# First cross attention of an eight-layer kernel: per-head 24-row score products, some row maxima through ScalarE copies and fp16 folds, and turns cut short for batches that do not exist

### What does this kernel compute?

```python
H = 16                                   # heads of 8 features
q = (layernorm(x) @ Wq)  -> (B, 16, 256, 8)
k = (ctx @ Wk)           -> (B, 16, 512, 8)
v = (ctx @ Wv)           -> (B, 16, 512, 8)
q = _layernorm(q, gq, bq); k = _layernorm(k, gk, bk)
scores = jnp.einsum('bhqd,bhkd->bhqk', q, k) * scale
attn = jax.nn.softmax(scores, axis=-1)
out = jnp.einsum('bhqk,bhkd->bhqd', attn, v)
x = x + out.reshape(B, Sq, D) @ Wo
```

### What was edited?

The queries of a head are read from its own 24 (or, with the maximum, 25) partitions, with the keys of the same partitions, and QT0 and QT1 lose their zero-padded copies: one VectorE copy fills each, where there were four and two on VectorE and two on ScalarE. Of the 32 score tiles of a turn the second one of each of the first 12 heads is copied by ScalarE to SBUF as fp16; VectorE folds four of them at a time by three elementwise maxima (512 to 256, 128 and 64 columns) and one reduce. In the very first preparation all tiles are still reduced directly. The last two turns are written out after the loop: the seventh prepares nothing, the eighth prepares nothing and makes no score tiles. Semaphore counts of later layers shift accordingly.

```diff
@@ -397,8 +398,9 @@
         KA = sb("l0_KA", [P, KT, H0, SLOT], F16, at=l0)
 
 
-        QT0 = sb("l0_QT0", [P, 4, H0 // 4, SQ], F16, at=l0)
-        QT1 = sb("l0_QT1", [P, 4, H0 // 4, SQ], F16, at=l0)
+        QT0 = sb("l0_QT0", [P, H0 // 4, SQ], F16, at=l0)
+        QT1 = sb("l0_QT1", [P, H0 // 4, SQ], F16, at=l0)
+        SM = sb("l0_SM", [P, 2, 4, SK], F16, at=l0)
         KTT = sb("l0_KT", [P, 2, H0 // 4, SK], F16, at=l0)
         V0 = sb("l0_V", [P, 2, KT, H0, SLOT], at=l0)
         PT0 = sb("l0_PT", [P, 8, KT, SQ], at=l0)
@@ -411,15 +413,18 @@
 
         AT_CONTEXT, AT_TOKENS, AT_KV, AT_Q = 0, 1, (2, 3), 4
         STEPS0 = 19
-        L0_OWN = 2 * STEPS0 + B * (STEPS0 + 1)
-
-        MAX_DIVIDE, MAX_ADD = 4, 10
+        L0_OWN = 2 * STEPS0 + (B - 2) * (STEPS0 + 1) + 2
+        COPIED = 12
+        DIRECT, GROUPS = NS0 - COPIED, COPIED // 4
+
+        def copied(n):
+            return n % 2 == 1 and n // 2 < COPIED
+
+        def reduced(n):
+            return sum(not copied(m) for m in range(n + 1))
+
+        MAX_DIVIDE, MAX_ADD = 2, 6
         H_SELECT, H_FLIP, H_PROJECT = 0, 2, 4
-
-        def slots_with_maxima(r, copy):
-
-            at = slice(SLOT * r, SLOT * r + NEGMAX + 1)
-            return copy(QT1[at, r], bk(2).bitcast(F16)[at].rearrange("p (g q) -> p g q", q=SQ))
 
         def l0_gpsimd(pool):
 
@@ -453,18 +458,18 @@
             for u in range(2):
                 pool.memset(V0[:, u, :, :, HD0:HD0 + 1], 1.0).then_inc(S["l0_init"], 1)
             values(1, 0)
-            pool.memset(QT0[:], 0.0).then_inc(S["l0_init"], 1)
             tokens(2)
-            pool.memset(QT1[:], 0.0).then_inc(S["l0_init"], 1)
             context(1, 2)
             setup2_gpsimd(pool)
-            with pool.Fori(0, B // 2) as i:
+            with pool.Fori(0, B // 2 - 1) as i:
                 for u in range(2):
                     b = 2 * i + u
                     tokens(b + 3)
                     pool.wait_ge(S["l0_ST"], b * H0 + 1)
                     values(b + 2, 1 - u)
-                    context((b + 2) % B, b + 3)
+                    context(b + 2, b + 3)
+            pool.wait_ge(S["l0_ST"], (B - 2) * H0 + 1)
+            values(B, 1)
 
         def l0_vector(dve):
             def tokens(own, batch, turn):
@@ -475,9 +480,7 @@
             def queries(turn):
 
                 dve.wait_ge(S["l0_slotT"], turn)
-                for r in range(4):
-                    at = slice(SLOT * r, SLOT * r + NEGMAX)
-                    dve.tensor_copy(QT0[at, r], bk(7).bitcast(F16)[at].rearrange("p (g q) -> p g q", q=SQ)).then_inc(S["l0_QT0"], 1)
+                dve.tensor_copy(QT0[:], bk(7).bitcast(F16).rearrange("p (g q) -> p g q", q=SQ)).then_inc(S["l0_QT0"], 1)
 
             def operands(own, turn, u, between):
 
@@ -513,19 +516,36 @@
                 dve.tensor_tensor(QA[:, u, :, :, 2 * HD0:3 * HD0], q, QA[:, u, :, :, 0:HD0], ALU.subtract)
                 dve.tensor_tensor(KA[:, :, :, HD0:2 * HD0], k, KA[:, :, :, 0:HD0], ALU.subtract).then_inc(S["l0_slots"], 1)
 
-            def maxima(turn, u, tiles):
-
-                for n in tiles:
-                    dve.wait_ge(S["l0_S"], (turn - 1) * NS0 + n + 1)
-                    dve.tensor_reduce(QA[:, u, n % QT, n // QT, NEGMAX:NEGMAX + 1], bk(4 + n % 2), AX.X, ALU.max,
-                                      negate=True).then_inc(S["l0_max"], 1)
+            def maximum(turn, u, n):
+
+                dve.wait_ge(S["l0_S"], (turn - 1) * NS0 + n + 1)
+                dve.tensor_reduce(QA[:, u, n % QT, n // QT, NEGMAX:NEGMAX + 1], bk(4 + n % 2), AX.X, ALU.max,
+                                  negate=True).then_inc(S["l0_max"], 1)
+
+            def group_maxima(b, v, g):
+
+                done = (GROUPS * b + g) * 3
+                t = SM[:, (GROUPS * v + g) % 2]
+                dve.wait_ge(S["l0_cp"], COPIED * b + 4 * g + 4)
+                for k, n in enumerate((SK // 2, SK // 4, SK // 8)):
+                    dve.tensor_tensor(t[:, :, 0:n], t[:, :, 0:n], t[:, :, n:2 * n], ALU.max).then_inc(S["l0_fold"], 1)
+                    dve.wait_ge(S["l0_fold"], done + k + 1)
+                dve.tensor_reduce(QA[:, 1 - v, 1, 4 * g:4 * g + 4, NEGMAX:NEGMAX + 1], t[:, :, 0:SK // 8], AX.X, ALU.max,
+                                  negate=True).then_inc(S["l0_group"], 1)
+
+            def maxima_of(b, v):
+
+                for h in range(H0):
+                    for n in (2 * h, 2 * h + 1):
+                        if not copied(n):
+                            yield lambda n=n: maximum(b + 2, 1 - v, n)
+                    if h % 4 == 3 and h < COPIED:
+                        yield lambda g=h // 4: group_maxima(b, v, g)
 
             def with_maxima(turn):
 
                 dve.wait_ge(S["l0_maxT"], turn)
-                for r in range(2, 4):
-                    ins = slots_with_maxima(r, lambda to, at: dve.tensor_copy(to, at))
-                ins.then_inc(S["l0_QT1b"], 1)
+                dve.tensor_copy(QT1[:], bk(2).bitcast(F16).rearrange("p (g q) -> p g q", q=SQ)).then_inc(S["l0_QT1"], 1)
 
             def divide(own, b):
 
@@ -540,23 +560,29 @@
                 x = X[:, bass.ds(QT * b, QT), :]
                 dve.tensor_tensor(x, bk(6)[:, SQ:].rearrange("p (t d) -> p t d", d=D), x, ALU.add).then_inc(S["x"], 1)
 
-            def turn(own, b, u, first=False):
-                tiles = iter(range(NS0))
+            def turn(own, b, u, first=False, prepare=True, score=True):
+                todo = iter(maxima_of(b, u) if score else ())
+                calls = itertools.count()
 
                 def some(n):
-                    maxima(b + 2, 1 - u, [next(tiles) for _ in range(n)])
-
-                tokens(own, (b + 2) % B, b + 3)
+                    for one in itertools.islice(todo, n):
+                        one()
+
+                if prepare:
+                    tokens(own, b + 2, b + 3)
                 some(MAX_DIVIDE)
                 if not first:
                     divide(own, b - 1)
                 some(MAX_ADD - MAX_DIVIDE)
                 if not first:
                     add(b - 1)
-                operands(own, b + 3, u, lambda: some(1))
-                maxima(b + 2, 1 - u, tiles)
-                with_maxima(b + 2)
-                queries(b + 3)
+                if prepare:
+                    operands(own, b + 3, u, lambda: some(1 if next(calls) % 6 != 5 else 0))
+                some(NS0)
+                if score:
+                    with_maxima(b + 2)
+                if prepare:
+                    queries(b + 3)
 
             own = Tally(S["dve"], 2 * STEPS0)
             own.at(0)
@@ -564,7 +590,6 @@
             weights0_vector(dve)
             dve.wait_ge(S["l0_init"], 3)
             operands(own, 1, 0, lambda: None)
-            dve.wait_ge(S["l0_init"], 7)
             queries(1)
             dve.wait_ge(S["loaded_rest"], 16 * len(loads_rest))
             tokens(own, 1, 2)
@@ -572,8 +597,8 @@
             wmean_vector(dve)
             operands(own, 2, 1, lambda: None)
             own.end()
-            maxima(1, 0, range(NS0))
-            dve.wait_ge(S["l0_init"], 8)
+            for n in range(NS0):
+                maximum(1, 0, n)
             with_maxima(1)
             queries(2)
             own = Tally(S["dve"], 2 * STEPS0 + 1, 2 * STEPS0)
@@ -582,13 +607,15 @@
                 turn(own, u, u, first=(u == 0))
             own.end()
             own = Tally(S["dve"], 2 * (STEPS0 + 1), 2 * STEPS0 - 1)
-            with dve.Fori(1, B // 2) as i:
+            with dve.Fori(1, B // 2 - 1) as i:
                 own.at(i)
                 for u in range(2):
                     turn(own, 2 * i + u, u)
             own.end()
-            own = Tally(S["dve"], 1, L0_OWN - 1)
+            own = Tally(S["dve"], 3, L0_OWN - 3)
             own.at(0)
+            turn(own, B - 2, 0, prepare=False)
+            turn(own, B - 1, 1, prepare=False, score=False)
             divide(own, B - 1)
             add(B - 1)
             dve.wait_ge(S["x"], B)
@@ -617,42 +644,45 @@
                 act.activation(qk[:, 0:QT, :], q, ACT.Copy).then_inc(S["l0_vt"], 1)
                 act.activation(sq[:, 0:QT, :], q, ACT.Square).then_inc(S["l0_qk"], 1)
 
-            def with_maxima(turn):
-
-                act.wait_ge(S["l0_maxT"], turn)
-                for r in range(2):
-                    slots_with_maxima(r, lambda to, at: act.activation(to, at, ACT.Copy)).then_inc(S["l0_QT1"], 1)
+            def copy_scores(b, u, h):
+
+                if h % 4 == 0 and not (isinstance(b, int) and GROUPS * b + h // 4 < 2):
+                    act.wait_ge(S["l0_group"], GROUPS * b + h // 4 - 1)
+                act.wait_ge(S["l0_S"], (b + 1) * NS0 + 2 * h + 2)
+                act.activation(SM[:, (GROUPS * u + h // 4) % 2, h % 4, :], bk(5), ACT.Copy).then_inc(S["l0_cp"], 1)
 
             def heads_out(b):
 
                 act.wait_ge(S["l0_otT"], b + 1)
```

(148 more changed lines are left out.)

1 line of the change is left out of this document (removed).

### What did one profiled run look like?

How to read it: one execution, slowest core, us unless ns; L and a number is a source line. 1 busy time by engine, 2 the same in 40 slices (tenths; PEclk the granted TensorE clock), 3 DMA queues, 4 the chain that set the end, 5 groups by cost and what they waited for, 6 DMA issues and landing times.

```text
span 1723.5 us, 24906 instructions
## 1 busy us (share of the span) xinstructions
PE 1330.5 (77%) x8064; PEld 857.6 (50%) x8064; DVE 1326.4 (77%) x2727; ACT 646.2 (37%) x1071; POOL 230.4 (13%) x243
## 2 busy tenths in 40 slices
PE   2577888787436369999999569999989999976670
PEld 1244545444225234444444327677667677664560
DVE  6888888887878769999989788767857867854547
ACT  1156665654223233333333214433433433423440
POOL 3600000000012100000000121021111111201530
PEclk9689999998557669999999679999999999988895
DMA  6000000000000000000000000000000000000200
GB/s 185 1 1 1 2 1 0 0 0 0 0 0 0 9 10 18 20 21 18 23 18 14 1 0 1 2 0 0 0 1 1 1 0 0 0 1 0 74 24 24
DMA packets 24527, 20.42 MB, mean 12 GB/s; under 512 B 3054, under 2 KB 20763, under 8 KB 24475
## 3 DMA queue, kind: packets, MB, share of 16 engines
q1 hardware_dynamic: 24474, 19.74, 3.8%
HBM read 18.65 MB, written 1.05 MB: 11 GB/s over the span
## 4 chain that ended last, share of the span: by engine, by line
PE 55%; DVE 21%; issue 15%; ACT 5%; POOL 2%; DVEq 0%; SPq 0%; DMA 0%; POOLq 0%; ACTq 0%
PE psum L1852 10%; PE psum L1420 6%; PE psum L1403 3%; PE psum L1405 3%; PE psum L1404 3%; DVE l_QA L520 3%; PE psum L1797 2%; PE psum L1833 2%; PE psum L1834 2%; PE psum L1786 2%; PE psum L1810 2%; PE psum L1787 2%; PE psum L1408 2%; POOL rstd L377 2%; DVE st L362 1%
## 5 line engine op out<-in xcount | busy, mean ns | idle before, releaser
L377 POOL TENSOR_TENSOR rstd<-ve,mhalf 128x2 f32<-128x2 f32 (+3 forms) x58 | 55.6, 959 | 1409.9 <-DVE ve L368 1409.9
L520 DVE TENSOR_REDUCE l_QA<-psum 128x1 f16<-128x512 f32 x288 | 190.7, 687 | 35.8 <-PE psum L753 35.5
L1740 ACT ACTIVATE l_PT<-psum 128x512 f32<-128x512 f32 x192 | 112.0, 596 | 189.5 <-PE psum L1834 188.4
L1852 PEld LDWEIGHTS psum<-l_V,l_PT 128*128 128x128 f32 x1536 | 176.5, 192 | 7.8 <-issue 3.8
L1852 PE MATMUL psum<-l_V,l_PT 128*128 128x65 f32 x1536 | 177.7, 273 | 0.0
L636 ACT ACTIVATE l_PT<-psum 128x1024 f32<-128x1024 f32 x128 | 131.6, 1028 | 91.5 <-PE psum L811 90.9
L753 PE MATMUL psum<-l_KT,l_QT 128*128 128x512 f16 x288 | 113.9, 398 | 56.5 <-DVE l_QA L520 49.9
L1455 ACT ACTIVATE e_fg<-psum,eb1T 128x512 f32<-128x512 f32 x128 | 88.0, 687 | 171.1 <-PE psum L1405 171.1
L1637 DVE TENSOR_REDUCE l_nm<-psum 128x1 f32<-128x768 f32 x144 | 130.2, 950 | 26.8 <-PE psum L1811 24.5
L1420 PE MATMUL psum<-e_a,e_wT 128*128 128x512 f32 x258 | 131.6, 591 | 0.0
L1484 DVE TENSOR_SCALAR e_l<-psum,eb1T 128x512 f32<-128x512 f32 x128 | 96.1, 751 | 27.7 <-PE psum L1405 26.0
(11 more groups left out here) (398 smaller groups left out, 2640.1 us busy)
## 6 DMA issues: line engine op xcount, KB each, us to landing
e_wn<-in_L_ffn_w SPq DMA_DIRECT2D x33, 128.0 KB, 2.0
l_m<-in_mask_Bx1xSxS_if SPq DMA_DIRECT2D x8, 512.0 KB, 3.3
e_wn<-in_L_ffn_w SPq DMA_DIRECT2D x33, 64.0 KB, 1.8
padb<-in_mask_BxS_ik SPq DMA_DIRECT2D x1, 1024.0 KB
out<-X SPq DMA_DIRECT2D x2, 512.0 KB, 3.2
X<-in_x SPq DMA_DIRECT2D x1, 896.0 KB, 11.3
Wkv<-in_L_xattn_Wkv SPq DMA_DIRECT2D x1, 512.0 KB
CT<-in_ctx SPq DMA_DIRECT2D x1, 256.0 KB, 2.8
```

Of the source, the lines that this page charges most:

```text
L520: dve.tensor_reduce(QA[:, u, n % QT, n // QT, NEGMAX:NEGMAX + 1], bk(4 + n % 2), AX.X, ALU.max, negate=True).then_inc(S["l0_max"], 1)
L1740: act.activation(PT2[:, h % 2, 2 * k:2 * k + 2, :], bk(n % 2).rearrange("p (k q) -> p k q", q=SQ), ACT.Exp).then_inc(S["l2_P"], 1)
L1852: ins = pe.matmul(bk(2 + c % 2)[:, at:at + HD2 + 1], PT2[:, h % 2, t, j * P:(j + 1) * P], V2[:, u, t, h, :], start=(t == 0), stop=(t == KB ...
```

### How fast was the old version?

| what | before |
|---|---|
| median of 3 runs | 1723.88 us |
| profiled execution, its own time | 1725.3 us |
| span of its trace | 1723.5 us |
| TensorE busy | 1330.5 us (77%) |
| VectorE busy | 1326.4 us (77%) |
| ScalarE busy | 646.2 us (37%) |
| start of the residual add of batch 0, of batch 7 | 149.3 us, 425.6 us |

### What was expected?

VectorE was taken to set the pace, at 34.1 of a 40.1 us turn. Savings of 27 us in six turns, 19 in the eighth and 12 in the seventh, 58 less 2, gave 1668 us, 8 in 10 between 1645 and 1694.

### What happened to the run time?

The kernel now needs 5.0% more time.

The changed kernel took 1809.87 us (median of 4 runs, 1807.77 to 1812.84) beside 1723.47 us: a ratio of 1.0497, 95% interval 1.0448 to 1.0546. It is 86 us slower, where 56 us faster was forecast.

What follows compares the result with a forecast made beforehand.

Steps and rivals of the forecast that it cites:

- Products over 24 rows stream the same columns, so I give them no time.: Score products on TensorE: reading 24 rows streams the same columns as before, so no time was counted for it.
- Three engines near 30 us, each with some waiting, make a turn of about 35.5 us.: Full turns of the first cross attention: about 35.5 us, 4.5 us saved in each of six turns, 27 us.
- ScalarE's copies were to relieve VectorE by 7.5 us a turn: Each full turn: VectorE loses 12 of 32 reduces at 0.62 us each, 7.5 us; ScalarE gains 12 copies of about 0.6 us.
- The strongest way to slower: ScalarE copies between exponentials lengthen waits; turns 46 us, denser TensorE work costs later clock: about 1740 us; slower by over 1%: 0.02.
- The last two turns: Seventh turn loses the preparation, 12 us saved; eighth loses the score tiles too, 19 us saved.
- The fold itself: VectorE gains three fold groups a full turn, folds nearer half time: 1.9 us each with waits, 5.7 us in all.

### Why was the prediction wrong?

The main cause of the 86 us is the clock of TensorE. The score products read 24 or 25 partitions instead of 128, and in the turns that use them the granted clock is 0.60 to 0.66 instead of 1.00: with the two levels of 1.2 and 2.4 GHz, TensorE runs at the lower one for some two thirds to four fifths of the time. With the narrow products alone put into the kernel before, nothing else changed, the time went from 1725.6 to 1811.3 us and a turn from 40.1 to about 51 us. With only half of the narrow columns it was 1772.7 us. (These two are single runs; the kernel before stayed within 1717.7 and 1737.9 us in 26 runs.) With full-width products put back into the changed kernel the time fell from 1809.9 to 1753.3 us and the clock in the turns rose to 0.93.

Beside it stands a second, separate cause. In the changed kernel with full-width products the ScalarE copies and the folds still made a turn 47.8 us long, 7.7 us more than before, through waits between the three engines.

The windows bear out the first cause for one turn of before, of the kernel with the narrow products alone and of the changed kernel, in this order (length, busy of TensorE, weight loads, VectorE, ScalarE, GpSimd, clock):

```profile
core 0: us, PE busy (x) PEld busy (x) DVE busy (x) ACT busy (x) POOL busy (x), PEclk, DMA share, GB/s
149.30:189.40 40.10, 32.36 (x297) 19.10 (x296) 34.13 (x71) 24.56 (x35) 2.44 (x4) 1.00 0.00 1
```

```profile
218.70:270.70 52.00, 47.13 (x297) 24.24 (x296) 34.58 (x71) 24.94 (x35) 2.43 (x4) 0.60 0.01 1
```

```profile
275.50:331.60 56.10, 45.29 (x299) 23.55 (x296) 29.85 (x67) 28.05 (x44) 2.48 (x4) 0.62 0.00 1
```

The Trainium skill, TensorE: Matmul & The Clock Gate, section "What's actually happening", says that the clock gate is set by how busy TensorE has been recently. In this case TensorE's busy time does not tell it alone: 47.13 of 52.00 us busy stood beside a clock of 0.60, and 32.36 of 40.10 us beside 1.00.

Point by point:

- "Products over 24 rows stream the same columns, so I give them no time." This is the step that failed. The single product does keep its length at full clock: 0.39 us over 512 columns both before and after. But the term is not nothing, because at the low clock all products of the layer, the untouched ones too, are longer: a block of 32 value products took 3.63 us instead of 1.93. The Trainium skill, TensorE: Matmul & The Clock Gate, section "Why this matters for your kernels", says that a single product over 32 rows takes as long as one over 128 and that the gain lies in several row groups at work together. The first half agrees with the 0.39 us; the second was not tried here.
- "Three engines near 30 us, each with some waiting, make a turn of about 35.5 us." This failed too, on its own. The busy times of two engines were well forecast: VectorE 30.1 us (29.5 forecast), ScalarE 28.0 (30). TensorE's was not, with 43.8 to 45.5 us in the changed kernel. But with full-width products and a clock of 0.93, copies and folds still made the turn 47.8 us. Three queues that each run in order and wait for one another took longer together than the longest of them. The fold stood directly behind the fourth copy and ahead of the next head's direct tile: VectorE waited for ScalarE, TensorE for VectorE's bank, ScalarE for TensorE. Folding two heads later took 3.6 us off each turn, with the same work and no higher a clock (0.92).
- ScalarE's copies were to relieve VectorE by 7.5 us a turn. They made its work shorter and not the turn. With the copies alone (no folds at all, full-width products, last turns cut) the kernel took 1714.5 us, against 1694.2 us where VectorE reduced all tiles. VectorE was 6.4 us lighter a turn and waited 12.4 us for tiles; the turn grew from 40.1 to 42.7 us. What exactly in ScalarE's line does it, the 0.6 us between two exponentials or one bank that is now read mostly by ScalarE, was not separated, and a part may be the clock, which was 0.92 to 0.96 in these turns instead of 1.00.
- The strongest way to slower was named as ScalarE's copy in line between two exponentials, growing waits, a turn of 46 us and a clock lost in later stages: 1740 us. The waits were real: with full-width products a turn took 47.8 us. The clock was lost in this layer and not in later ones, where 1295.1 us stand beside 1297.9. The narrow products' part in it was not seen.
- The last two turns: 31 us saved was forecast. With this part alone the kernel took 1694.2 us, 31.4 below 1725.6. That the two numbers agree is in part luck: in the traces the cut turns give 26 us, and the rest lies outside them, mostly ahead of the first residual add. The last three intervals between residual adds took 88.2 us instead of 114.3. In the changed kernel, at the low clock, they took 124.3 us, where a full turn takes 55 to 56.
- The fold itself, forecast at 1.9 us a group with the folds near half rate: 692, 425 and 293 ns for the three folds and 426 for the reduce, 1.9 us from the first start to the last end. This step was right.

The account of the 86 us, in the order in which the kernels stack, each by its ratio to the kernel before (1724 us):

| step | ratio | difference | last residual add of the layer, against the step before |
|---|---|---|---|
| last two turns cut | 0.983 | -29 us | 394.8 us, -31 (425.6 before the change) |
| plus 12 copies on ScalarE a turn | 0.9931 | +17 us | 410.7 us, +16 |
| plus folds, two heads late | 0.9999 | +12 us | 424.7 us, +14 |
| folds put directly behind the fourth copy | 1.0161 | +28 us | 452.4 us, +28 |
| plus narrow products, with two slot copies a turn instead of eight | 1.0497 | +58 us | 511.9 us, +59 |

Each ratio is known to 5 to 8 us, so the third column alone would leave 17 and 12 rough; the traces in the last column agree with them.

The last step holds the gain of the fewer slot copies as well, which was not measured by itself; narrow products alone, on the kernel before, cost 86 us. That this equals the whole loss is chance: in the changed kernel they stand for 58 us, and the other four steps add up to 28. The 28 us of the fold's place are the second largest term. What in the chip ties the clock to the rows is not shown by these runs, only that it does. Nor do they separate the number of rows from the alternation of narrow with full products.

### What carries over to other kernels?

Before narrowing the contraction of products that are not the limit, look at the granted clock of the stretch: here 24 rows instead of 128 saved no time in a product (0.39 us either way) and took the clock from 1.00 to 0.60, for everything that TensorE ran there. Moving work from one engine to another in a tightly coupled loop has to be reckoned along the order of each queue, not by sums of busy time. Try to place the consumer of another engine's result a few steps behind it: here two heads later gave 3.6 us a turn. Cutting turns whose results nobody reads was the only part of the change that was shown to pay, and it gave 1.7% alone.

### What did the runs show of the hardware that was not expected?

- Products over 24 or 25 partitions: granted clock of a turn 0.60 with all score products narrow, 0.79 to 0.92 with the transposed ones alone, 1.00 with full rows, at the same number of instructions on each engine.
- A fold of 1024 fp16 elements took 692 ns where an elementwise product of 768 f32 elements took 947 ns. The Trainium skill, VectorE: DVE Perf Modes, section "What auto-detection actually checks", says that the engine takes a mode of twice the rate if every tensor is 16-bit with a step of one element; the trace agrees, the folds of 1024 and 512 elements (692 and 425 ns) being 0.52 ns an element apart, half of the 1.04 ns between the rows with f32 operands of 768 and 512 elements (947 and 680 ns). The forecast had counted on about this rate.
